# Pad rows of the expert lists: stored one by one between SyncE's loads instead of all in a row

## The chip, the cores and the metric

The kernel runs on one core of one Trainium2 chip. The metric is the device time of one launch in microseconds (us), the slowest core's, which is the only one here. SyncE (SP) does no arithmetic in this kernel: it issues nearly all plain DMAs and waits on semaphores ahead of them. GpSimd (POOL) issues the indirect ones.

## The reference: what is computed

A layer of a vision transformer with a mixture of experts, all in f32 in and out, for 16 images of 1024 patches and one class token each (16400 tokens of 256 values):

```
h = patches(x + pos_emb) @ dense_w + dense_b          # and cls_tok in front
n = layernorm(h)
h = h + (rope(n @ W_Q) @ rope(n @ W_K)^T * decay) @ (n @ W_V)
t = layernorm(h)
rw, re = top_k(softmax(t @ router_w^T), 2);  rw /= sum(rw)
for e in range(8):
    y = gelu(t @ w1[e] + b1[e]) @ w2[e] + b2[e]
    out = out + combine[:, e] * y                     # combine holds rw where e was chosen
```

Each token goes through its two best experts only, and the kernel uses that.

## The kernel before, in words

The first phase (function `phase1`) goes through 32 blocks of 512 tokens: patches, projections, retention, layer norms, router. For each token it writes a record of 272 numbers into the DRAM tensor `records` twice, once into the list of its lower-numbered chosen expert and once into that of the higher one. The place is an index computed by VectorE (DVE), and the write is an indirect DMA of GpSimd (L1351), eight per block. There are seven lists of either kind, each with its own region of DRAM.

The second phase (function `phase2`) works on tiles of 512 rows, each tile two halves of 256 rows, and each half belongs to one expert. Tiles 0 to 35 are the first half of the phase (lower lists) and write their results to the DRAM tensor `partial`; tiles 36 to 71 are the second half (higher lists), load the partial result and write the output. A list's length is not a multiple of 256, so its last half reads up to 255 rows past its end. That is what pad rows are for: for each list a block of 256 rows from the input `pads` is stored at the list's end in `records` (seven for the lower lists, seven for the higher ones) and in `partial` (seven). The ends are known only when the last token is placed: DVE writes them to `end_of` and raises `table` (L1254). SP reads an end with `values_load` (L423), a TENSOR_LOAD of one number and a few register instructions, and stores 272 KB (L428, L432) or 256 KB (L433) from DRAM to DRAM.

Per tile t of the second phase SP does this: `load_w1` (L1488) waits until the first product of tile t-2 is done (`h_mm`), reads the experts' numbers (L1452) and copies both halves' weights of 512 KB each from `every` to `w_sb`, within SBUF (L1497). `load` (L1475) waits until tile t-4's buffer is free (`t_mm`, `share_here`, `residual_done`), reads two places (L1456) and loads 2 x 272 KB of records to `x_in` (L1485). In SP's turn t stand the weights of tile t+2 and the records of tile t+4. From tile 36 on ScalarE (ACT) copies the weights (L1628), and SP loads `partial` instead (L1512). `schedule` writes turns 0 to 3 out, then a hardware loop of 7 passes of four turns, then the middle and the second half.

TensorE (PE) does in its turn t the transposes of tile t+2 (L1524), the first product of tile t+1 (L1581, the name `first` in the code) and the second product of tile t (L1602). `first` waits for `w_sb` and for DVE's `x_lo`; the second product for DVE's `g_lo` and for the buffer that DVE empties at L1726. ACT does the casts to `x_hi` and `g_hi`, the gelu and the residual (L1656); GpSimd issues the writes of the results (L1765).

The weights of tiles 0 and 1 and the records of tiles 0 to 3 are loaded at the end of the first phase already. Two waits guard the pad rows: SP waits on `pads_stored` for 10 stores at the end of turn 3 (L1552; 3 are stored early by L393 to L395), before the first tile whose rows can lie at a list's end, and for all 24 before turn 32 (L1545), where tiles of the second half are loaded first.

Of the kernel before, what the change touches and what calls it, by code (L numbers as in the profile page):

```python
# [39 lines left out]
D = 256  # L40
# [6 lines left out]
E = 8  # L47
# [12 lines left out]
STEPS = 4  # L60
# [21 lines left out]
def vit_kernel(nc, x_fm, pos_fm, dense_w, dense_b, bias_cols, cls_rows, wq, wk, wv, router_fm, w1, b1_fm, w2, b2,  # L82
               rope, mask, ident, iota, before, rows, cls_row, starts, steps, numbers, pads, out):
    records = nc.dram_tensor("records", [2 * START_A, REC], F32, kind="Internal").ap()
    partial = nc.dram_tensor("partial", [START_A + (LISTS + SPARE) * HALF, D], F32, kind="Internal").ap()

    top = ExitStack()
    with top:  # L88
        def sem(name):
            return top.enter_context(nc.semaphore(name))  # L90

        def wait(eng, s, value):

            if not isinstance(value, int) or value > 0:
                eng.wait_ge(s, value)

        def sb(name, shape, dt=F32):
            return top.enter_context(nc.sbuf_tensor(name, shape, dt))


        pair = [top.enter_context(nc.psum_tensor(f"pair{n}", [P, 2, 512], F32)) for n in range(4)]
        raw = sb("raw", [P, E, 2, KC, D])
        expert_of = sb("expert_of", [P, 2 * KIND], I32)
        record_of = sb("record_of", [P, 2 * KIND], I32)
        due_of = sb("due_of", [P, NA], I32)
        share = sb("share", [P, STEPS, TILES])
        row_of = sb("row_of", [P, STEPS, TILES], U32)
        b1_sb = sb("b1_sb", [P, E, KC])
        ident_sb = sb("ident_sb", [P, P])

        scattered = [sem(f"scattered{j}") for j in range(NJ)]
        cls_scattered, pads_stored = sem("cls_scattered"), sem("pads_stored")
        arrivals = [(s, SCATTERS * B) for s in scattered] + [(cls_scattered, 32)]
        raw_loaded, table_ready = sem("raw_loaded"), sem("table_ready")
        o_mm, placed = sem("o_mm"), sem("placed")

        tokens = phase1(nc, sem, wait, pair, raw, expert_of, record_of, due_of, b1_sb, ident_sb, scattered, cls_scattered,
                        pads_stored, raw_loaded, table_ready, o_mm, placed, records, partial, x_fm, pos_fm, dense_w, dense_b,
                        bias_cols, cls_rows, wq, wk, wv, router_fm, w1, w2, b1_fm, rope, mask, ident, iota, before, rows,
                        cls_row, starts, steps, numbers, pads)  # L120
        experts = phase2(nc, top, sem, wait, pair, raw, expert_of, record_of, due_of, share, row_of, b1_sb, ident_sb,
                         arrivals, pads_stored, table_ready, o_mm, placed, records, partial, b2, out)

        block = top.enter_context(nc.Block())

        @block.sync
        def _(sp):
            tokens.sync(sp, experts)
            experts.sync(sp)

        @block.tensor
        def _(pe):
            tokens.tensor(pe, experts)
            experts.tensor(pe)

        @block.scalar
        def _(act):
            tokens.scalar(act, experts)
            experts.scalar(act)

        @block.vector
        def _(dve):
            tables = tokens.vector(dve, experts)
            experts.vector(dve, *tables)

        @block.gpsimd
        def _(pool):
            tokens.gpsimd(pool, experts)
            experts.gpsimd(pool)


def phase1(nc, sem, wait, pair, raw, expert_of, record_of, due_of, b1_sb, ident_sb, scattered, cls_scattered, pads_stored,
# [3 lines left out]
    with ctx:  # L156
# [209 lines left out]
        def sync(sp, experts):  # L366
            early = ((h0[:, 1, 0, 0:D], cls_rows), (dense_sb[:, :, 0:D], dense_w.rearrange("(k p) n -> p k n", p=P)),
                     (router_sb[:, :, :], router_fm), (bias_cols_sb[:, :, :], bias_cols),
                     (pos_sb, pos_fm), (ident_sb[:, :], ident),
                     (query_key(qkv_sb)[:, 0, :, :], wq.rearrange("(k p) n -> p k n", p=P)),  # L370
                     (query_key(qkv_sb)[:, 1, :, :], wk.rearrange("(k p) n -> p k n", p=P)),
                     (value(qkv_sb)[:, :, 0:D], wv.rearrange("(k p) n -> p k n", p=P)), (bias_sb[:, 0:D], dense_b))
            late = ((rows_sb[:, :, :], rows), (cls_row_sb[:, :], cls_row),
                    (starts_sb[:, :], starts), (iota_sb[:, :], iota),
                    (before_sb[:, :, :], before), (rope_sb[:, :, :, :], rope), (mask_sb[:, :], mask),
                    (steps_sb[:, :], steps), (numbers_sb[:, :], numbers), (b1_sb[:, :, :], b1_fm))

            def load_x(i, j):

                wait(sp, x_hi_done, own(i, j, -1))  # L380
                wait(sp, x_lo_done, own(i, j, -1))
                sp.dma_start(x_sb[:, :, :], x_fm[bass.ds(NJ * i + j, 1)].rearrange("a p k t -> (a p) k t"))\
                    .then_inc(x_loaded, 16)

            for dst, src in early:
                sp.dma_start(dst, src).then_inc(early_loaded, 16)
            load_x(0, 0)
            for dst, src in late:
                sp.dma_start(dst, src).then_inc(loaded, 16)
            load_x(0, 1)  # L390

            spare = SPARE * HALF
            sp.dma_start(records[START_A - spare:START_A], pads[spare:2 * spare]).then_inc(pads_stored, 16)  # L393
            sp.dma_start(records[2 * START_A - spare:], pads[3 * spare:]).then_inc(pads_stored, 16)
            sp.dma_start(partial[START_A - spare:START_A], pads[0:spare, 0:D]).then_inc(pads_stored, 16)  # L395
            for e in range(E):
                for m, w in enumerate((w1, w2)):
                    sp.dma_start(raw[:, e, m, :, :], w[e].rearrange("(k p) n -> p k n", p=P)).then_inc(raw_loaded, 16)
            def turn(i, j):
                if lives(i, j, 2):  # L400
                    load_x(image(i, j, 2), j)
                if is_last(i, j):

                    sp.wait_ge(h0_mm, 2 * NB)
                    sp.wait_ge(h0_done, 2 * NB)
                    sp.wait_ge(first_ready, 2)
                    for n in range(NJ):
                        sp.wait_ge(scattered[n], SCATTERS * FIRST_FROM // NJ)
                    sp.wait_ge(cls_scattered, 32)
                    for n in range(STEPS):  # L410
                        experts.load(sp, 0, n)
                    sp.wait_ge(q_mm, 2 * NB)
                    experts.load_b2(sp)
                if is_last(i, j, -1):
                    sp.wait_ge(o_mm, 2 * NB)
                    for n in range(2):
                        experts.load_w1(sp, 0, n)

            schedule(sp, turn)

            def end(m, e, most):

                return nc.values_load(end_of[0:1, m * E + e:m * E + e + 1], engines=[sp.engine], min_val=0,  # L423
                                      max_val=most - HALF)

            sp.wait_ge(table, 2)
            for e in range(LISTS):
                sp.dma_start(records[bass.ds(end(0, e, 2 * START_A), HALF)],  # L428
                             pads[(2 * LISTS + e) * HALF:(2 * LISTS + e + 1) * HALF]).then_inc(pads_stored, 16)
            for e in range(LISTS):  # L430
                last = end(1, e + 1, START_A)
                sp.dma_start(records[bass.ds(last, HALF)], pads[e * HALF:(e + 1) * HALF]).then_inc(pads_stored, 16)  # L432
                sp.dma_start(partial[bass.ds(last, HALF)], pads[e * HALF:(e + 1) * HALF, 0:D]).then_inc(pads_stored, 16)  # L433

        def tensor(pe, experts):
            def split_product(dst, x, w, x_stationary, low_ready=None):
# [948 lines left out]
def phase2(nc, ctx, sem, wait, pair, raw, expert_of, record_of, due_of, share, row_of, b1_sb, ident_sb, arrivals,  # L1385
# [54 lines left out]
    def at(i, j, d):  # L1440

        return i + (j + d) // STEPS, (j + d) % STEPS
# [95 lines left out]
            dve.tensor_tensor(x_lo[:, j % 2, k, :], pair[0][:, k, :], x_hi[:, j % 2, k, :].bitcast(F32),  # L1538
                              ALU.subtract).then_inc(x_lo_done, 1)

    def sync(sp):
        def turn(i, j, second):
            if isinstance(i, int) and i == TURNS // 2 - 1 and j == 0:
                sp.wait_ge(table_ready, 5)
# [2 lines left out]
                load_w1(sp, *at(i, j, 2))  # L1547
            if lives(i, j, STEPS):
                load(sp, *at(i, j, STEPS), second)
            if isinstance(i, int) and i == 0 and j == STEPS - 1:  # L1550
                sp.wait_ge(table_ready, 2)
                sp.wait_ge(pads_stored, 16 * (3 + LISTS))  # L1552
                for s, count in arrivals:
                    sp.wait_ge(s, count)
# [298 lines left out]
```

## Time and profile before

| | us |
|---|---|
| median of 3 runs | 1400.76 (1400.64 to 1402.86) |
| the profiled execution | 1400.57 |
| its span, first to last instruction | 1398.6 |
| PE busy | 1295.9 (93%) |
| DVE busy | 1188.1 (85%) |
| GpSimd busy | 805.6 (58%) |
| ACT busy | 641.1 (46%) |
| mean granted TensorE clock | 0.977 of full |

The span is read in three stretches: the first phase up to about 850 us, the change of phases up to about 925 us, and the tiles of the second phase after that, 72 in all, to the end. "Idle before" in a row is time in which the engine stood still just ahead of that instruction, and what stands behind the arrow is what ended it. SPq is SyncE's queue: DMA-issuing instructions and register reads are not counted as busy, but their time on the queue is shown.

### The profile page before, as it was taken

To read this page: it belongs to the slowest core of one execution; us is meant where nothing else is said; L and a number is where in the kernel's file an instruction comes from. 1 tells how busy PE (TensorE), PEld (TensorE's weight loads), DVE (VectorE), ACT (ScalarE), POOL (GpSimd) and SP (SyncE) were. 2 spreads that over 40 slices of the span, in tenths; PEclk is the share of its full clock that TensorE was granted. 3 is DMA by queue.
4 is the path that set the end of the run, shared out by engine and by line. 5 is a ranking of instruction groups with operands and counts; after the bars stand their busy time and mean duration, and the time that the engine had idled before them with its cause. 6 is when DMAs were issued, how large, how long until landed. Compare 5 with 4: busy or idle time off the path is not lost. (4 is left out here: it accounts for less than half of the span.)

```text
span 1398.6 us, 32993 instructions
## 1 busy us (share of the span) xinstructions
PE 1295.9 (93%) x8946; PEld 1188.6 (85%) x8947; DVE 1188.1 (85%) x3452; ACT 641.1 (46%) x1273; POOL 805.6 (58%) x811
## 2 busy tenths in 40 slices
PE   5799999999999999999999986589999999999995
PEld 5688888888888888888888875589999999999995
DVE  3689999999989989999898999488888888888885
ACT  1222323223232232322323235377777798888882
POOL 1236656656666566665666657155555556566665
PEclk9899999999999999999999998799999999999998
DMA  9501211212112121121211135878888878788872
GB/s 312 161 31 48 80 62 63 78 47 84 56 63 78 47 73 67 59 82 47 74 67 60 68 124 186 285 267 299 309 294 306 298 254 246 244 240 241 250 242 97
DMA packets 84456, 209.33 MB, mean 150 GB/s; under 512 B 15856, under 2 KB 25360, under 8 KB 83728
## 3 DMA queue, kind: packets, MB, share of 16 engines
q1 hardware_dynamic: 58224, 135.20, 31.3%
q0 software_dynamic: 26176, 73.47, 13.7%
q8 instruction: 25, 0.41, 0.1%
q14 instruction: 31, 0.25, 0.1%
HBM read 97.42 MB, written 84.90 MB: 130 GB/s over the span
## 5 line engine op out<-in xcount | busy, mean ns | idle before, releaser
L1351 POOL DMA_INDIRECT records<-rec,place_of x256 | 267.1, 1043 | 116.2 <-issue 68.5
L1581 PE MATMUL pair<-x_hi,w_sb 128*128 128x256 f32 x1152 | 227.4, 290 | 14.6 <-DMA w_sb<-every 14.6
L1602 PE MATMUL pair<-every,g_hi 128*128 x1152 | 226.3, 289 | 14.7 <-DVE raw L1726 5.3
L753 ACT ACTIVATE kt_sb<-pair,key_scale 128x256 f32<-128x256 f32 x128 | 50.1, 474 | 376.7 <-PE pair L532 376.7
L1765 POOL DMA_INDIRECT partial<-raw,row_of x144 | 142.1, 987 | 138.9 <-DVE raw L1726 104.3
L1602 PEld LDWEIGHTS pair<-every,g_hi 128*128 128x128 f32 x1152 | 187.2, 194 | 21.1 <-issue 21.0
L1581 PEld LDWEIGHTS pair<-x_hi,w_sb 128*128 128x128 f32 x1152 | 186.9, 194 | 14.8 <-DMA w_sb<-every 14.8
L1765 POOL DMA_INDIRECT out<-raw,row_of x144 | 143.8, 998 | 91.7 <-DVE raw L1726 45.9
L1602 PE MATMUL pair<-every,g_lo 128*128 x576 | 165.0, 286 | 0.0
L1581 PE MATMUL pair<-x_lo,w_sb 128*128 128x256 f32 x576 | 164.2, 285 | 0.0
L1639 ACT ACTIVATE pair<-pair,b_sb 128x256 f32<-128x256 f32 x288 | 118.8, 445 | 74.8 <-PE pair L1581 59.8
L1698 DVE TENSOR_TENSOR g_lo<-pair,g_hi 128x512 fp32r<-128x512 f32 x144 | 92.8, 686 | 67.7 <-ACT g_hi L1648 65.8
L1714 DVE SCALAR_TENSOR_TENSOR raw<-b_sb,share,raw 128x256 f32<-128x256 f32 x288 | 122.6, 481 | 16.7 <-issue 16.1
L565 PE MATMUL pair<-z_sb,q_sb 128*128 128x264 f32 x512 | 134.8, 386 | 0.0
L1726 DVE SCALAR_TENSOR_TENSOR raw<-pair,share,raw 128x256 f32<-128x256 f32 x288 | 119.2, 476 | 1.3 <-PE pair L1602 1.3
L1341 POOL TENSOR_TENSOR q_sb<-by_cos,by_sin 128x512 f32<-128x512 f32 x32 | 41.3, 1289 | 124.5 <-DVE by_sin L892 124.5
L565 PEld LDWEIGHTS pair<-z_sb,q_sb 128*128 128x128 f32 x512 | 97.1, 190 | 17.4 <-issue 0.2
L1602 PEld LDWEIGHTS pair<-every,g_lo 128*128 128x128 f32 x576 | 111.9, 194 | 0.0
L1581 PEld LDWEIGHTS pair<-x_lo,w_sb 128*128 128x128 f32 x576 | 111.8, 194 | 0.0
L913 DVE SCALAR_TENSOR_TENSOR z_sb<-z_sb,pair 128x528 f32<-128x528 f32 x112 | 78.6, 702 | 37.7 <-PE pair L549 33.0
L444 PE MATMUL pair<-a_hi,qkv_lo 128*128 128x512 f32 x256 | 106.7, 417 | 1.3 <-ACT z_sb L796 0.7
L549 PE MATMUL pair<-v_sb,kt_sb 128*128 128x264 f32 x448 | 105.1, 386 | 0.6 <-ACT kt_sb L753 0.6
(202 smaller groups left out, 3260.7 us busy)
## 6 DMA issues: line engine op xcount, KB each, us to landing
x_in<-records SPq DMA_DIRECT2D x144, 272.0 KB
w_sb<-every SPq DMA_DIRECT2D x72, 512.0 KB
raw<-partial SPq DMA_DIRECT2D x72, 256.0 KB
x_sb<-x_fm SPq DMA_DIRECT2D x32, 512.0 KB, 3.6
records<-rec,place_of POOLq DMA_INDIRECT x258, 2.4
raw<-w SPq DMA_DIRECT2D x16, 256.0 KB, 6.5
records<-pads SPq DMA_DIRECT2D x2, 1904.0 KB
records<-pads SPq DMA_DIRECT2D x14, 272.0 KB
```

The lines of the kernel that those rows point to most:

```text
L444: mm = pe.matmul(dst, lhs, rhs, start=(n == 0), stop=(n == len(passes) - 1))
L549: mm = pe.matmul(pair[c % 3][:, k, 0:DX], kt_sb[:, c, k * P:(k + 1) * P], v_sb[j][:, c, :], start=True, stop=True)
L565: pe.matmul(dst, q_sb[j][:, k, c * P:(c + 1) * P], z_sb[:, j * TILES + c, k, :], start=(k == 0), stop=False)
L913: dve.scalar_tensor_tensor(z_sb[:, n + 1, :, :], z_sb[:, n, :, :], DECAY, pair[c % 3][:, :, 0:DX], ALU.mult, ALU.add).then_inc(z_done, 1)
L1351: pool.indirect_dma_start(records, bass.IndirectOffsetOnAxis(ap=place_of[:, j, n, c:c + 1], axis=0), rec[:, j, c, :], None).then_inc(scatt ...
L1581: mm = pe.matmul(hidden(j)[:, f, rows], w[:, h, k, f * P:(f + 1) * P], x[:, o, k, rows], start=(n == 0), stop=(n == 3 * KC - 1))
L1602: mm = pe.matmul(dst, x[:, o, k, c * P:(c + 1) * P], w, start=(n == 0), stop=(n == 3 * KC - 1))
L1639: act.activation(rows, rows, ACT.Gelu, bias=b1_sb[:, bass.ds(e, 1), f:f + 1].rearrange("p a n -> p (a n)"))\
L1698: dve.tensor_tensor(g_lo[:, o, f, :], hidden(j)[:, f, :], g_hi[:, o, f, :].bitcast(F32), ALU.subtract).then_inc(g_lo_done, 1)
L1714: ins = dve.scalar_tensor_tensor(begun_with[:, j, c, :], b2_e, share[:, j, c:c + 1], begun_with[:, j, c, :], ALU.mult, ALU.add)
L1726: ins = dve.scalar_tensor_tensor(y_sb[:, j, c, :], pair[2][:, c // 2, (c % 2) * D:(c % 2) * D + D], share[:, j, c:c + 1], begun_with[:, j, ...
L1765: pool.indirect_dma_start(dst, bass.IndirectOffsetOnAxis(ap=row_of[:, j, c:c + 1], axis=0), y_sb[:, j, c, :], None).then_inc(written[j], 16)
```

## The change

Before, SP stored all 21 pad blocks in a row between the first phase's code and the second's. Now it stores three of the lower lists there (lists 0 to 2). The other four lower ones follow the record loads of turns 0 to 3, one in each. The seven blocks of the higher lists go to `records` in the loop over turns 4 to 31, one in each pass behind the record load of its second turn, and the seven blocks of `partial` one in each pass behind the record load of its fourth turn, all zeros from the same place of `pads`. Each of these 14 reads its list's end for itself; before, a higher list's two stores shared one read. Both waits on `pads_stored` stay where they are and ask for the same counts.

```diff
--- before.py
+++ after.py
@@ -125,8 +125,8 @@
 
         @block.sync
         def _(sp):
-            tokens.sync(sp, experts)
-            experts.sync(sp)
+            stores = tokens.sync(sp, experts)
+            experts.sync(sp, *stores)
 
         @block.tensor
         def _(pe):
@@ -420,17 +420,26 @@
 
             def end(m, e, most):
 
-                return nc.values_load(end_of[0:1, m * E + e:m * E + e + 1], engines=[sp.engine], min_val=0,
-                                      max_val=most - HALF)
-
-            sp.wait_ge(table, 2)
-            for e in range(LISTS):
+                return nc.values_load(end_of[0:1, bass.ds(m * E + e, 1)], engines=[sp.engine], min_val=0, max_val=most - HALF)
+
+            def pad_lower(e):
+
                 sp.dma_start(records[bass.ds(end(0, e, 2 * START_A), HALF)],
                              pads[(2 * LISTS + e) * HALF:(2 * LISTS + e + 1) * HALF]).then_inc(pads_stored, 16)
-            for e in range(LISTS):
-                last = end(1, e + 1, START_A)
-                sp.dma_start(records[bass.ds(last, HALF)], pads[e * HALF:(e + 1) * HALF]).then_inc(pads_stored, 16)
-                sp.dma_start(partial[bass.ds(last, HALF)], pads[e * HALF:(e + 1) * HALF, 0:D]).then_inc(pads_stored, 16)
+
+            def pad_higher(e):
+
+                sp.dma_start(records[bass.ds(end(1, e, START_A), HALF)], pads[bass.ds((e - 1) * HALF, HALF)])\
+                    .then_inc(pads_stored, 16)
+
+            def pad_partial(e):
+
+                sp.dma_start(partial[bass.ds(end(1, e, START_A), HALF)], pads[0:HALF, 0:D]).then_inc(pads_stored, 16)
+
+            sp.wait_ge(table, 2)
+            for e in range(LISTS - STEPS):
+                pad_lower(e)
+            return pad_lower, pad_higher, pad_partial
 
         def tensor(pe, experts):
             def split_product(dst, x, w, x_stationary, low_ready=None):
@@ -1538,7 +1547,9 @@
             dve.tensor_tensor(x_lo[:, j % 2, k, :], pair[0][:, k, :], x_hi[:, j % 2, k, :].bitcast(F32),
                               ALU.subtract).then_inc(x_lo_done, 1)
 
-    def sync(sp):
+    def sync(sp, pad_lower, pad_higher, pad_partial):
+        assert TURNS // 2 - 2 == LISTS
+
         def turn(i, j, second):
             if isinstance(i, int) and i == TURNS // 2 - 1 and j == 0:
                 sp.wait_ge(table_ready, 5)
@@ -1547,6 +1558,12 @@
                 load_w1(sp, *at(i, j, 2))
             if lives(i, j, STEPS):
                 load(sp, *at(i, j, STEPS), second)
+            if isinstance(i, int) and i == 0:
+                pad_lower(LISTS - STEPS + j)
+            if not isinstance(i, int) and not second and j == 1:
+                pad_higher(i)
+            if not isinstance(i, int) and not second and j == 3:
+                pad_partial(i)
             if isinstance(i, int) and i == 0 and j == STEPS - 1:
                 sp.wait_ge(table_ready, 2)
                 sp.wait_ge(pads_stored, 16 * (3 + LISTS))
```

SP's queue where the first phase's code ends, before: the read and the two stores of the last higher list, then the weights of tile 2 (`w_sb<-every`; `every` holds all experts' weights).

```order
L423 TENSOR_LOAD end_of
L423 ISA x2
L432 ISA
L432 DMA records<-pads 16x4352
L433 ISA
L433 DMA partial<-pads 256x256
L1452 TENSOR_LOAD expert_of [waits w_lo_done,h_mm]
L1452 ISA x2
L1497 ISA
L1497 DMA w_sb<-every 128x1024
```

The same place now: the third lower list's store, and right behind it the weights of tile 2.

```order
L423 TENSOR_LOAD end_of
L423 ISA x2
L427 ISA
L427 DMA records<-pads 16x4352
L1461 TENSOR_LOAD expert_of [waits w_lo_done,h_mm]
L1461 ISA x2
L1506 ISA
L1506 DMA w_sb<-every 128x1024
L1461 TENSOR_LOAD expert_of
L1461 ISA x2
L1506 ISA
L1506 DMA w_sb<-every 128x1024
```

Of 14 reads and 21 stores ahead of tile 2's weights, 3 reads and 3 stores are left.

SP's queue in the loop, before, from the record load of a pass's second turn on to the weights of the third turn:

```order
L1456 ISA
L1456 TENSOR_LOAD record_of
L1456 ISA x2
L1485 ISA
L1485 DMA x_in<-records 128x544
L95 ISA
L1452 REGISTER_ALU [waits h_mm]
L1452 TENSOR_LOAD expert_of
L1452 ISA x2
```

The same place now:

```order
L1494 ISA
L1494 DMA x_in<-records 128x544
L423 ISA
L423 TENSOR_LOAD end_of
L423 ISA x2
L432 ISA
L432 DMA records<-pads 16x4352
L95 ISA
L1461 REGISTER_ALU [waits h_mm]
L1461 TENSOR_LOAD expert_of
```

A read of `end_of` and a store of 16 x 4352 numbers stand between the records and the next weights.

SP's queue at the loop's end, before, and what follows it, the weights in turn 32 behind the wait on `pads_stored`:

```order
L1485 ISA
L1485 DMA x_in<-records 128x544
L1464 REGISTER_ALU
L1464 COMPARE_AND_BRANCH
L1452 TENSOR_LOAD expert_of [waits h_mm,table_ready,pads_stored]
L1452 ISA x2
```

The same place now:

```order
L1494 ISA
L1494 DMA x_in<-records 128x544
L423 TENSOR_LOAD end_of
L423 ISA x2
L437 ISA
L437 DMA partial<-pads 256x256
L1473 REGISTER_ALU
L1473 COMPARE_AND_BRANCH
L1461 TENSOR_LOAD expert_of [waits h_mm,table_ready,pads_stored]
L1461 ISA x2
```

The last `partial` store is the last thing issued ahead of that wait. On the other four engines the instructions and their order are the same as before.

## Rows read from the trace of the kernel before

**Rows 1.** Timeline of PE, 838 to 935 us: start, duration, instruction, idle before.
```profile
867.95 1.07 PE L1524 MATMUL pair<-ident_sb,x_in 128*128 128x128 f32 x8
...
879.92 1.18 PE L1524 MATMUL pair<-ident_sb,x_in 128*128 128x128 f32 x8
895.67 0.58 PE L1581 MATMUL pair<-x_hi,w_sb 128*128 128x256 f32 x1 [14.57 <-DMA w_sb<-every]
```

**Rows 2.** Chain of waits, 790 to 925 us: start, duration, what.
```profile
863.47 0.88 SPq L423
...
868.63 0.53 SPq L428
...
891.64 3.98 DMA w_sb<-every
895.67 5.35 PE pair L1581 x24
...
904.76 2.88 PE pair L1581 x24
```

**Rows 3.** Timeline of SP's queue, 838 to 935 us.
```profile
858.11 5.30 SPq L1497 DMA_DIRECT2D w_sb<-every  x4
...
889.07 0.52 SPq L433 DMA_DIRECT2D partial<-pads  x1
890.41 1.75 SPq L1497 DMA_DIRECT2D w_sb<-every  x2
...
916.47 1.80 SPq L1497 DMA_DIRECT2D w_sb<-every  x2
```

**Rows 4.** Timelines of DVE and ACT: what else the work behind tile 2 waits for.
```profile
879.44 1.66 DVE L1726 SCALAR_TENSOR_TENSOR raw<-pair,share,raw 128x256 f32<-128x256 f32 x4
...
870.40 2.08 ACT L1656 ACTIVATE raw<-x_in 128x256 f32<-128x256 f32 x4
```

**Rows 5.** Stretches: length, busy PE PEld DVE ACT POOL, PEclk, DMA share, GB/s.
```profile
863.00:890.00 27.00, 14.33 (x92) 13.72 (x90) 20.75 (x47) 12.18 (x26) 13.39 (x14) 0.75 0.92 303
...
880.00:882.00 2.00, 1.10 (x9) 0.86 (x7) 1.64 (x4) 1.09 (x2) 0.09 (x1) 0.95 0.77 243
```

**Rows 6.** Reads and stores of pads (ns min/median/max); DMA landing (last number, us).
```profile
L423 SPq TENSOR_LOAD <-end_of x14: 264/352/941, 863.5 to 887.5; - x14
...
L428 SPq DMA_DIRECT2D records<-pads x7: 522/533/634, 864.8 to 874.0; - x7
...
records<-rec,place_of POOLq DMA_INDIRECT x258, 2.4
```

**Rows 7.** SP's waits, 924 to 1120 us: total, times, longest.
```profile
SPq L95 <- ACT raw L1656: 28.3, 27, 1.9
```

**Rows 8.** Timeline of SP's queue in the loop and at its end.
```profile
1019.22 1.77 SPq L1497 DMA_DIRECT2D w_sb<-every  x2
...
1115.40 1.86 SPq L1485 DMA_DIRECT2D x_in<-records  x2
1118.29 1.71 SPq L1497 DMA_DIRECT2D w_sb<-every  x2
```

**Rows 9.** Stretches in the loop, columns as in rows 5.
```profile
1023.00:1024.00 1.00, 1.00 (x11) 1.00 (x10) 1.00 (x3) 0.90 (x3) 0.00 (x0) 1.00 1.01 410
1024.00:1025.00 1.00, 0.82 (x7) 0.62 (x7) 0.82 (x2) 0.28 (x1) 0.94 (x1) 1.00 0.41 160
...
1008.00:1036.00 28.00, 27.31 (x225) 26.52 (x224) 23.67 (x57) 22.26 (x49) 15.72 (x16) 1.00 0.88 303
```

**Rows 10.** Chain of waits: first product of tile 6 and of tile 34.
```profile
929.87 2.86 PE pair L1581 x24
...
1127.98 2.86 PE pair L1581 x24
```

**Rows 11.** PE's reads of expert numbers (ns min/median/max), first and second half.
```profile
L1452 PEldq TENSOR_LOAD <-expert_of x55: 297/631/973, 924.7 to 1115.5; - x55
...
L1452 PEldq TENSOR_LOAD <-expert_of x62: 295/312/705, 1155.4 to 1355.3; - x62
```

## The prediction

> **What bounds the kernel now.** I read the page's engine rows first (PE is busy for 93% of the span), then the waits of all engines where the phases change, then PE's timeline there. The largest single stall of the second phase is one row: PE ends the transposes of tile 3 at 879.92 + 1.18 = 881.10 us and starts the first product of tile 2 at 895.67, having waited 14.57 us for `w_sb` [rows 1]. The chain of waits tells why the weights came late: SP had issued the copies of tiles 0 and 1 from 858.11 to 863.41 [rows 3] and then began at 863.47 with the first read of a list's end [rows 2]; the last of 21 stores was issued at 889.07 + 0.52 = 889.59, and only then came tile 2's two copies, from 890.41 [rows 3]. They landed 3.98 us after the second was issued, and PE went on [rows 2]. So 26.1 us of SP's queue stand in the chain here. A second cost stands behind the stall: the 24 matmuls of tile 2's first product took 5.35 us against 2.88 us for tile 3's [rows 2], at the lower of the clock's two levels (1.2 against 2.4 GHz), because PE had stood still. After that the second phase hangs on PE: from the first product of tile 6 to that of tile 34 are (1127.98 - 929.87) / 28 = 7.08 us per tile [rows 10], nearly all matmuls.
>
> **The stores that leave the queue.** Three reads and stores stay ahead. The third was issued at 868.63 + 0.53 = 869.16 [rows 2], so SP comes to tile 2's copies at 869.2 and not at 889.6, 20.4 us sooner. The wait on the first product of tile 0 is over by then: PE turned to the next transposes at 867.95 [rows 1]. Four copies with their reads took 5.30 us [rows 3], two take 2.65, so the second is issued by about 871.9. The landing of 3.98 us gives 875.9. The engines' backlog is the stricter bound: four copies of 512 KB, three stores of 272 KB, two copies more and some 12 indirect writes of 136 KB make 5.6 MB from 858.1 on, at 303 GB/s [rows 5] 18.5 us, so 876.6. PE needs the weights at 881.10. They are 4.5 us early, and the whole wait goes: -14.57.
>
> What is late next? The second product of tile 1 needs the buffer that DVE empties until 879.44 + 1.66 = 881.10 [rows 4], three microseconds before PE gets to it. The records of tile 4 wait on ACT's residual, done at 872.48 [rows 4], and stand behind tile 2's copies: issued by about 875.6, wanted at 887. A store follows (1.6 us), then tile 3's copies, issued by 880 and landed by about 884; PE wants them at 881.10 + 2.88 (product of tile 2) + 2.87 (a second product) + 0.87 (transposes), thus near 887.7. They too are covered, by 4 us.
>
> **The clock.** In 880 to 882 us the granted clock was 0.95 on average: it had come back to the upper level while PE was still working, before the stall [rows 5]. Without the stall tile 2's first product starts at 881.10 in that level and takes 2.88 instead of 5.35: -2.47. The bounds are 0 and -2.47, and I take the full value, since the row shows the level at that very time.
>
> **The wait on 10 stores at the end of turn 3.** Now the tenth store is issued just ahead of it. Landing is bounded by 2.4 us (the indirect writes, [rows 6]) and 3.98 us (copies behind a full queue, [rows 2]). Behind SP's wait stand the copies of tile 6. Before, they were issued at 916.47 [rows 3] for a product at 929.87 [rows 10]: 13.4 us, of which 4.8 to land (below) and at most 2 + 4 for store and wait. Cover is left: 0. Tables and scattered records are ready long before.
>
> **The stores in the loop.** A store with its read costs SP 0.26 to 0.94 for the read and 0.52 to 0.63 for the issue [rows 6], with some 0.45 of register work: 1.2 to 2.0 us; the first three, among heavy traffic, took (869.16 - 863.47) / 3 = 1.90. Two per pass make 2.4 to 4.0 us. SP waited 28.3 us in 28 tiles [rows 7], 4.0 us per pass of four. So the work just fits into SP's own waiting and does not lengthen its turn. It shifts loads, though. Tile 20's weights are issued from 1019.22 [rows 8]; the DMA engines are full to 1024 and at 0.41 right after [rows 9], so the copy takes some 4.8 us; the product starts at 929.87 + 14 x 7.075 = 1028.9 [rows 10]. That leaves 4.9 us of cover. A store ahead uses 2.0 us of SP and 272 KB / 303 GB/s = 0.9 us of the engines, together 2.9: covered, and SP's waits win it back over the next two tiles. The DMA share rises from 0.88 by 528 KB in 8.5 MB, a sixteenth, to 0.94 [rows 9].
>
> The Trainium skill, DMA: Bandwidth & Descriptors, section Queues, rings and completion order, says that each DMA engine takes a queue's descriptors in ring order. By that rule a weight copy cannot overtake the store ahead of it, and the store's 0.9 us is to be added, as above; it is the rule behind the first rival below.
>
> **The wait on all 24 stores before turn 32.** The last store goes out right before it. SP's records there were issued until 1115.40 + 1.86 = 1117.26 and tile 34's weights from 1118.29 [rows 8]. Now: 1117.26, 1.2 to 2.0 for the store, 2.4 to 3.98 to land, about 1 for the next read: 1121.9 to 1124.2, which is 3.6 to 5.9 us late against 4.9 us of cover. Cost 0 to 1.0 us; I take 0, as more than half of that span lies under the cover.
>
> **PE's own reads.** Before each second product PE reads two experts' numbers; they take 631 ns at the median in the first half and 312 in the second, 973 at most [rows 11]. The longer ones fall together with heavy copies within SBUF. When a store pushes a copy back by 2 to 3 us, more of it can meet these reads, on 14 tiles: from 14 x 2 x (0.312 - 0.631) = -8.9 us to 14 x 2 x (0.973 - 0.631) = +9.6 us. Copy and read mostly meet already, so I take a value near zero, 0.1 us per tile: +1.4.
>
> **The sum.** 1400.57 - 14.57 - 2.47 + 1.4 = 1384.93 us for the profiled execution (span 1398.6, with 1.97 around it). The median of the runs is 0.19 above that execution: 1385.1 us. All other engines' orders are unchanged, and the second half is a chain on PE that shifts as a whole.
>
> **Rivals.**
> 1. The first half gives much of it back, as SP or its DMA ring becomes the bound. For it: SP's waits of 4.0 us per pass are no larger than the dearest two stores, and reads lengthen with traffic. If 16 reads per pass each take 0.1 us longer, 1.6 x 7 = 11.2 us, less the cover of 4.9 leaves 6.3: 1391.4. If each of the 14 stores' 0.9 us came on top of PE's path, 12.6 us: 1397.7. Against: the cover of 4.9 us per tile. Sign in the trace: PE waits on `w_sb` in the loop.
> 2. Tile 2's weights are still late, behind the three stores, or the clock stays low: up to 3 us of wait and 2.47 of clock return, 1388 to 1390.6. Against: 4.5 us of cover.
> 3. Slower than before: PE's reads of expert numbers grow to their worst on all 32 tiles of the first half from tile 4 on, since SP's loads now come later within a tile for good. 32 x 2 x 0.342 = 21.9 us, more than the 17.04 gained: 1405.6. It decides from 0.53 us per tile on. Against: stores run from DRAM to DRAM, and the median read of 631 ns is well below the worst, though copies within SBUF already run in every tile.
> 4. The stall stays, since something else holds tile 2's copies: 1400.8. The copies' other conditions (weights split, tile 0's product) were over at 867.95 at the latest, so there is little room for it.
> 5. More is gained, as shifted copies free PE's reads: down to 1381, half the bound of 8.9 us.
>
> **How the numbers follow.** Forecast 0.66, rival 1 0.17, rival 2 0.06, rival 3 0.03, rival 4 0.03, rival 5 0.05. The likeliest is 1385.1, with its own range 1382.5 to 1389. To hold 8 in 10 the range takes in rivals 2 and 5 and the lower part of rival 1: 1381 to 1393. A difference of 0.2% (2.8 us) is about what a measurement of this kernel tells from none: faster 0.94, same 0.03, slower 0.03.
>
> **What would show it.** The profile after should have PE start tile 2's first product within 1 us of the transposes of tile 3 (near 881) and take 2.9 us for it; SP should issue tile 2's copies from 870 on; in the loop SP's waits for the residual should fall from 28 us to below 6, with no wait of PE on `w_sb` above 1 us; turn 32's wait should cost PE nothing; the tile period should stay at 7.1 us. The prediction is wrong if PE waits on `w_sb` anew anywhere, or if the period in the first half rises by more than 0.15 us.

## The result, and the profile after

The changed kernel takes 1388.36 us at the median (1384.25 to 1388.84, 4 runs) against 1401.67 us for the kernel before (1400.64 to 1402.86, 4 runs): a ratio of 0.9898, 95% interval 0.9877 to 0.992. The interval lies below 1, so the kernel is faster, by 1.0%. The time is within the forecast's range of 1381 to 1393 and 3.3 us above the forecast of 1385.1. That forecast was counted from 1400.76 us for the kernel before, and this one is compared with 1401.67: the gain is 13.3 us, where 15.7 were forecast. The profiled execution took 1388.84 us with a span of 1386.9 us, 11.7 less than 1398.6. Five more runs of the same kernel on another occasion gave 1387.14 us (1382.0 to 1391.55), ratio 0.9889, interval 0.9872 to 0.9905.

Lines 1456, 1485, 1497, 1581, 1602 and 1656 of the kernel before are 1465, 1494, 1506, 1598, 1619 and 1673 now; the first lower stores are at L427, the loop's at L432 and L437. The chain of waits of the kernel after, 855 to 1140 us, answers to [rows 2] and [rows 10]; columns are start, duration, what.

```profile
875.27 5.38 PE pair L1619 x24
880.65 0.87 PE pair L1533 x8
881.53 2.88 PE pair L1598 x24
...
888.16 2.88 PE pair L1598 x24
...
913.79 2.87 PE pair L1598 x24
...
1094.20 2.88 PE pair L1598 x24
...
1106.07 4.50 DMA partial<-pads
1112.82 3.67 DMA w_sb<-every
1116.53 3.15 PE pair L1598 x24
```

Tile 2's first product starts right behind the transposes, 14.1 us earlier than in [rows 2], and takes 2.88 us instead of 5.35: the 14.57 us of [rows 1] are gone, and the product runs at the upper level of the clock. The row above it differs too: the second product of tile 0 took 5.38 us, where it had taken 4.34 (from 875.58 to 879.92). From tile 6 at 913.79 to tile 31 at 1094.20 are 7.216 us per tile, where it had been 7.07. And a new link stands in the chain near the end of the first half: a store of pads, its landing, tile 34's weights, PE.

SP's queue in the timeline of the kernel after, which answers to [rows 3] and [rows 8]:

```profile
864.48 4.25 SPq L427 DMA_DIRECT2D records<-pads  x3
869.81 1.98 SPq L1506 DMA_DIRECT2D w_sb<-every  x2
...
1106.07 0.62 SPq L437 DMA_DIRECT2D partial<-pads  x1
1111.35 1.95 SPq L1506 DMA_DIRECT2D w_sb<-every  x2
```

Tile 2's copies go out from 869.81, 20.6 us sooner. Before turn 32 SP stands still between the last store and tile 34's weights. SP's waits from 904 to 1110 us (total, times, longest), which answer to [rows 7]:

```profile
SPq L95 <- ACT raw L1673: 10.1, 15, 1.1
SPq L1503 <- DMA partial<-pads: 3.6, 1, 3.6
```

SP still waits for ACT in 15 turns, 10.1 us in all, so it is not the bound of the loop. The two lines of L1598 and L1619 below are PE's first and second product. PE's waits from 850 us on, and PE's reads of expert numbers from 911 to 1106 us (ns min/median/max), which answer to [rows 1] and [rows 11]:

```profile
PE pair L1619 <- issue: 9.5, 18, 0.8
...
PE pair L1598 <- DMA w_sb<-every: 1.2, 1, 1.2
```
```profile
L1461 PEldq TENSOR_LOAD <-expert_of x54: 294/872/1000, 914.5 to 1103.4; - x54
```

The one wait on weights left is 1.2 us for tile 34's, which SP issues behind the wait on all 24 stores ahead of turn 32. "issue" ahead of L1619 is time in which PE's sequencer reads the experts' numbers, and such a read now takes 872 ns at the median, 631 before.

**Where the 11.7 us come from.** Starts of the first products, from PE's timeline: tile 0 to tile 6 take 50.50 us, 66.27 before (-15.8); tile 6 to 31 take 7.216 x 25 instead of 7.068 x 25 (+3.7); tile 31 to 35 29.22 instead of 28.37 (+0.9); from there to the end -0.2; and tile 0 itself started 0.3 us sooner. Together -11.7.

### The profile page after: what moved, and what is told of

Its sections match the earlier page's. It is cut to its first block and busy times, and to the rows that moved or that the text cites. A ratio compares the mean times of both kernels' runs of the same rounds, so it can differ in the third digit from the quotient of the medians.

```text
span 1386.9 us, 33028 instructions
## 1 busy us (share of the span) xinstructions
PE 1293.7 (93%) x8946; PEld 1186.9 (86%) x8947; DVE 1188.2 (86%) x3452; ACT 639.8 (46%) x1273; POOL 806.9 (58%) x811
## 5 line engine op out<-in xcount | busy, mean ns | idle before, releaser
L1619 PE MATMUL pair<-every,g_hi 128*128 x1152 | 225.7, 289 | 18.9 <-issue 9.5
L1598 PE MATMUL pair<-x_hi,w_sb 128*128 128x256 f32 x1152 | 225.5, 289 | 1.2 <-DMA w_sb<-every 1.2
L1619 PEld LDWEIGHTS pair<-every,g_hi 128*128 128x128 f32 x1152 | 187.3, 194 | 24.9 <-issue 24.6
L1598 PEld LDWEIGHTS pair<-x_hi,w_sb 128*128 128x128 f32 x1152 | 185.3, 192 | 1.5 <-DMA w_sb<-every 1.5
L1619 PE MATMUL pair<-every,g_lo 128*128 x576 | 164.8, 286 | 0.0
L1598 PE MATMUL pair<-x_lo,w_sb 128*128 128x256 f32 x576 | 163.4, 284 | 0.0
L1619 PEld LDWEIGHTS pair<-every,g_lo 128*128 128x128 f32 x576 | 112.0, 194 | 0.0
L1598 PEld LDWEIGHTS pair<-x_lo,w_sb 128*128 128x128 f32 x576 | 110.9, 193 | 0.0
```

The source lines that it names most:

```text
L1598: mm = pe.matmul(hidden(j)[:, f, rows], w[:, h, k, f * P:(f + 1) * P], x[:, o, k, rows], start=(n == 0), stop=(n == 3 * KC - 1))
L1619: mm = pe.matmul(dst, x[:, o, k, c * P:(c + 1) * P], w, start=(n == 0), stop=(n == 3 * KC - 1))
```

## The experiments

The kernels share the code up to tile 0's first product, and yet it starts anywhere from 861.5 to 864.9 us in the profiled executions. Differences of 1 to 3 us are therefore read from within the second phase. One row per kernel: from tile 0's first product to tile 6's, the period from tile 6 to 31, tile 31 to tile 35, from tile 0's first product to the end of the span, and the median of PE's reads from 925 to 1105 us.

| kernel | tile 0 to 6, us | period, us | 31 to 35, us | to the end, us | PE's read, ns |
|---|---|---|---|---|---|
| before | 66.27 | 7.068 | 28.37 | 535.2 | 631 |
| after | 50.50 | 7.216 | 29.22 | 523.9 | 878 |
| after_again | 49.58 | 7.235 | 31.77 | 526.1 | 874 |
| lower_only | 65.88 | 7.073 | 28.34 | 534.7 | 672 |
| lower_first | 52.96 | 7.096 | 32.59 | 526.8 | 685 |
| reads_only | 67.31 | 7.179 | 28.32 | 538.8 | 842 |
| stores_only | 67.99 | 7.150 | 28.00 | 538.5 | 757 |
| turn_earlier | 49.61 | 7.219 | 28.38 | 522.2 | 836 |
| before_records | 49.25 | 7.158 | 28.51 | 520.7 | 835 |
| before_records_2 | 49.97 | 7.161 | 28.13 | 521.0 | 780 |
| both_moves | 49.21 | 7.198 | 28.23 | 521.3 | 812 |
| pool_stores | 49.58 | 7.224 | 31.95 | 524.4 | 774 |
| pair_once | 49.77 | 7.056 | 28.88 | 518.9 | 589 |
| pair_behind | 50.43 | 7.040 | 28.25 | 518.5 | 575 |

**lower_only**: four lower stores in turns 0 to 3, all others in front.

```diff
             for e in range(LISTS - STEPS):
                 pad_lower(e)
+            for e in range(1, LISTS + 1):
+                pad_higher(e)
+                pad_partial(e)
```

> One part alone: the seven lower lists' stores as in the changed kernel (three ahead, four in turns 0 to 3), the fourteen others all in a row behind the first three, as before; nothing in the loop. Theory (the early gain is SP's queue ahead of tile 2's weights; the loop's cost is separate): SP comes to tile 2's copies about 15 us later than in the changed kernel, near 884, PE waits about 9 us for w_sb and loses the clock again (2.5 us), while the tile period returns to 7.07 and turn 32 costs nothing: about 1388.4 + 9 + 2.5 - 3.7 - 1.2 = 1395. Rival (the first half's longer period comes from the earlier start or another phase of the loads, not from the loop's stores): the period stays at 7.2 and the time is near 1399.

1398.87 us against 1401.6 for before, ratio 0.9984 (0.9974 to 0.9994), where 1395 was expected. The period is back at 7.07 and tile 31 to 35 at 28.3, as the theory has it. The size was wrong: each of the fourteen stores reads for itself here, which is seven reads more than before, and they ate what the four moved stores had saved. SP's queue in its timeline:

```profile
889.05 0.54 SPq L437 DMA_DIRECT2D partial<-pads  x1
890.42 1.77 SPq L1509 DMA_DIRECT2D w_sb<-every  x2
```

Tile 2's copies go out at 890.42, at the same place as in [rows 3], and PE waits 12.9 us. So neither the loop's stores nor the earlier start are in this run, and its period cannot tell theory from rival. The runs below can: with the late start the period is 7.15 and 7.18 (stores_only, reads_only), with the early one it is 7.04 to 7.06 (the pairs). The earlier start is not what makes it longer.

**lower_first**: all seven lower stores in front, the loop as in the changed kernel.

```diff
-            for e in range(LISTS - STEPS):
+            for e in range(LISTS):
                 pad_lower(e)
...
-            if isinstance(i, int) and i == 0:
-                pad_lower(LISTS - STEPS + j)
```

> The other way round: all seven lower stores in a row ahead of tile 2's weights, the loop's stores as in the changed kernel. Theory: seven reads and stores end near 874.5, tile 2's copies land near 881, just when PE wants them, so at most 1 us of wait and the same time as the changed kernel within 2 us (1387 to 1390). Rival (the early wait is set by the DMA engines' backlog rather than by SP's queue): four stores more of 0.9 us each delay the landing by 3.6 us over that, PE waits 3 to 5 us and 1391 to 1394 follows.

1387.0 us (1382.75 to 1392.09), ratio 0.9884 (0.9864 to 0.9904). PE waits 1.8 us for tile 2's weights, nearer to the theory's bound of 1 than to the rival's 3 to 5, and the median is the changed kernel's. It is not free, though. PE's wait was followed by the lower clock (granted 0.50 from 884 to 887 us), and from tile 0 to 6 this kernel takes 52.96 us, 2.5 more than the changed one. Two things were not expected. The period is 7.096, with the same loop code that gives 7.216 and 7.235 in two executions of the changed kernel (for the likely reason see PE's reads, below). And the wait before turn 32 is much dearer. Its chain:

```profile
1106.77 4.36 DMA partial<-pads
1113.12 3.99 DMA w_sb<-every
1117.16 5.49 PE pair L1596 x24
```

PE waited 3.34 us for tile 34's weights and did that product in 5.49 us, at the lower clock. The stretch from tile 31 to 35 is 4.2 us longer than before.

**reads_only**: the kernel before, two more reads by SP in every second turn, no store.

```diff
+            if not isinstance(i, int) and not second and j % 2 == 1:
+                for h in range(2):
+                    record(sp, i, j, h, 2 * START_A)
```

> The kernel before with two more reads of a number by SP behind the record loads of every second turn of the loop, and no store: SP's time of the stores (about 1.5 us) without their traffic. Theory (PE's reads of expert numbers get longer because the weight copies come later within the tile and meet them): the median of PE's reads rises from 631 ns towards 870 and the period from 7.07 to about 7.2, time about 1401.7 + 3.7 = 1405. Rival (the stores' traffic on the DMA engines does it): the period stays within 0.03 of 7.07 and the time is the same as before.

1404.0 us, ratio 1.0014 (1.0004 to 1.0024); period 7.179, PE's reads 842 ns. SP's time alone, with not one byte more on the DMA engines, gives three quarters of the loss of the changed kernel's loop. SP's waits for ACT from 912 to 1120 us fell from 30.2 to 17.3 us.

**stores_only**: the kernel before, fourteen stores to a spare tensor, no read.

```diff
+            if not isinstance(i, int) and not second and j == 1:
+                spare_record(i)    # scratch[i * HALF ...] <- pads[0:HALF]
+            if not isinstance(i, int) and not second and j == 3:
+                spare_partial(i)   # scratch2[i * HALF ...] <- pads[0:HALF, 0:D]
```

> The kernel before with fourteen stores more in the loop, of the same sizes at the same places as in the changed kernel, but to a spare tensor at a computed row, so without a read of end_of: the traffic with about 0.65 us of SP's time. Theory (shift of the copies): the period rises by 0.03 to 0.07, since SP's wait of 1.0 us per tile takes up most of the shift: 1402.5 to 1403.7. Rival (traffic): the period rises by the full 0.15 us to 7.2 and the time to 1405 or more.

1403.49 us, ratio 1.0013 (1.0003 to 1.0023); period 7.150, PE's reads 757 ns. The period rises by 0.08, just above the theory's 0.03 to 0.07 and about half of the rival's 0.15; the time is within the theory's 1402.5 to 1403.7. SP's waits for ACT fell here as well, to 16.7 us, so this run does not have the traffic without SP's time. Neither claim fits alone: each of the two ingredients takes time of SP, and with each PE's reads get longer.

**after_again** is the changed kernel, beside the next three.

> The changed kernel once more, on the chip and in the rounds of the three below. The median should be 1386 to 1389; its executions should spread by 4 to 8 us, against 2 to 3 us for the kernel before, if the wait before turn 32 costs PE a different amount each time (theory: 1.2 us in the profile at hand, up to 6 with the lost clock). If the spread is as small as before's, that theory is wrong.

1387.14 us, spread over 9.6 us (1382.0 to 1391.55); before spread over 3.1 us beside it. In the profiled execution, the slowest of the five, SP waited 4.6 us for the last store and PE 2.1 us for the weights, and tile 31 to 35 took 3.4 us more than before.

**turn_earlier**: the loop's stores one turn earlier.

```diff
-            if not isinstance(i, int) and not second and j == 1:
+            if not isinstance(i, int) and not second and j == 0:
                 pad_higher(i)
-            if not isinstance(i, int) and not second and j == 3:
+            if not isinstance(i, int) and not second and j == 2:
                 pad_partial(i)
```

> The changed kernel with the loop's two stores one turn earlier in each pass (behind the record loads of the first and third turn), so that the last one has a turn of 7 us to land before the wait at turn 32. Theory (that wait costs 1.2 us and more): PE waits for nothing at turn 32, the time falls by 1 to 4 us against the changed kernel run beside it, to 1384 to 1387, and the executions spread less. Rival (the wait is covered on most executions and the loop is all): the same median within 0.5 us.

The wait is gone, on SP and on PE, tile 31 to 35 takes 28.38 us, and the spread shrinks to 2.3 us (1387.73 to 1390.02). The median did not fall as expected: 1388.87 us. In the profiled execution the second phase is 1.7 us shorter than in the changed kernel's (522.2 against 523.9), but its first phase ended 1.8 us later. So it is shown that the store's place makes the wait; a gain in the median is not.

**before_records**: each store between the tile's weight copies and its record load.

```diff
             if lives(i, j, 2) and not is_second(*at(i, j, 2), second):
                 load_w1(sp, *at(i, j, 2))
+            (the three conditions with their stores)
             if lives(i, j, STEPS):
                 load(sp, *at(i, j, STEPS), second)
-            (the three conditions with their stores)
```

> The changed kernel with every store that stood behind a record load put ahead of it, between the tile's weight copies and its record load, in turns 0 to 3 and in the loop. There SP waits for ACT's residual anyway, 1.0 us per tile, so the store's 1.5 us should delay the next weight copies by 0.5 us and not by 1.5. Theory (PE's reads are stretched by late weight copies): the median of PE's reads falls from 872 ns back to 650 to 750 and the period from 7.22 to 7.10, 2 to 3 us less; the wait at turn 32 is short too, as a record load follows the last store: 1384 to 1386. Rival (traffic stretches the reads): no change of the period, and the time within 1 us of the changed kernel's.

1385.25 us (1384.13 to 1386.9), 521 us from the first product to the end. The period falls to 7.158, half of the way that was expected, and PE's reads to 835 ns, less than expected. **before_records_2** repeats it:

> The run before_records once more, beside the two others: stores between the weight copies and the record load. From the first product to the end it should again take some 521 us and the median should lie between 1384 and 1387; a phase of 524 us or more would mean that its lead over the changed kernel was chance.

1387.52 us (1386.57 to 1388.43), half a microsecond above the expected top; the phase and the period repeat (521.0 us, 7.161). The lead over the changed kernel is 3 us in the profiles and not clear in the medians.

**both_moves**: before_records with the loop's stores in the first and third turn.

> Both edits together: stores ahead of the record loads, and in the loop in the first and third turn. If the two gains are separate: 1 to 4 us for turn 32 and 2 to 3 us for the loop, 1382 to 1385. If before_records alone has already freed turn 32, the same as before_records within 0.5 us.

1386.19 us, phase 521.3 us: the same as before_records within what can be told, so that edit alone had freed turn 32.

**pool_stores**: the loop's stores by GpSimd, with a semaphore of their own.

```diff
+    def gpsimd(pool, pad_higher, pad_partial):
...
+            if not isinstance(i, int) and not second and j == 0:
+                pad_higher(i)
+            if not isinstance(i, int) and not second and j == 2:
+                pad_partial(i)
```

> The changed kernel with the loop's fourteen stores and their reads issued by GpSimd, behind its result writes of the first and third turn of each pass, on a semaphore of their own; SyncE's loop is then as in the kernel before. Same bytes on the same DMA engines, none of SP's time. Theory (SP's time shifts the weight copies and that stretches PE's reads): SP's wait for the residual is back at 28 us, PE's reads at 630 to 680 ns, the period at 7.07 to 7.09, and from the first product to the end 3 us less than in the changed kernel, if the wait before turn 32 stays short. Rival (traffic): the period stays at 7.15 or more.

1389.24 us, ratio 0.991 (0.9894 to 0.9927). The theory fell here, and the rival's period of 7.15 or more came. SP's waits in the loop, 912 to 1120 us:

```profile
SPq L95 <- ACT raw L1679: 25.1, 27, 1.8
SPq L95 <- DMA partial<-pads: 6.9, 1, 6.9
```

SP has nearly all its free time back, 25.1 us in 27 turns, and the period is still 7.224. So it need not be SP's time: the stores' traffic does it as well, or what they do to GpSimd's writes. The two were not separated. GpSimd's last store comes later than SP's would, SP waits 6.9 us for it and PE 2.8 us.

**pair_once**: before_records with both stores of a list behind one read, in the second turn.

```diff
             def pad_higher(e):
-                sp.dma_start(records[bass.ds(end(1, e, START_A), HALF)], ...
+                last = end(1, e, START_A)
+                sp.dma_start(records[bass.ds(last, HALF)], ...
+                sp.dma_start(partial[bass.ds(last, HALF)], pads[0:HALF, 0:D])...
```

> Stores ahead of the record loads as in the run before_records, but both stores of a list together behind one read, once per pass in its second turn: 7 reads of SP fewer, and two turns for the last store to land. If SP's time counts, the period is below that run's 7.16, at 7.11 to 7.14, and the time 0.5 to 1.5 us less; if traffic counts, a double burst is no better, and the period is 7.16 or more.

1385.68 us (1384.28 to 1386.59), ratio 0.9891 (0.9874 to 0.9907). The period is 7.056, below the expected 7.11 to 7.14, and 518.9 us from the first product to the end. **pair_behind** has the same pair behind the record load:

> Pairing alone: both stores of a list behind one read, once per pass, at the changed kernel's place behind the record load of the second turn; the four lower stores behind the record loads too. In the run pair_once pairing and place were changed together. If pairing does it (one tile in four disturbed instead of two, seven reads fewer), the period stays below 7.12 and PE's reads below 700 ns. If the place ahead of the record load does it, the period is 7.16 or more. The wait before turn 32 should cost PE nothing in either case.

1386.07 us (1383.1 to 1387.31), ratio 0.9894 (0.9877 to 0.991); period 7.040, 518.5 us. Pairing does it, not the place. The same bytes pass in the same loop, and the period is no longer than the 7.068 of the kernel before. A pair also saves one read of SP per pass; what that alone gives was not tried. PE's waits there, 925 to 1105 us, and its reads, 911 to 1106:

```profile
PE pair L1615 <- issue: 4.3, 11, 0.8
PE pair L1594 <- DMA w_sb<-every: 1.3, 3, 0.6
```
```profile
L1459 PEldq TENSOR_LOAD <-expert_of x56: 298/578/1029, 913.9 to 1105.0; - x56
```

The pair uses the cover up to its end: PE waits for weights three times, by 0.6 us at most. PE's reads are shorter than in the kernel before. In the profiles these two have the shortest second phase, 5 us below the changed kernel's and about 2 us below before_records'. Their medians of 1385.7 and 1386.1 lie below the changed kernel's 1387.1 and 1388.4, but the intervals of the ratios overlap, and before_records had 1385.25 in its first four runs. A best version is not shown.

## Why the prediction was right, and which steps missed

**The wait at tile 2: as forecast.** Copies issued from 869.8, no wait, nothing else late behind it; tiles 3 to 5 show no wait on weights or records.

**The clock: 2.47 forecast, 1.4 net.** The product of tile 2 took 2.88 us as forecast. But tile 0's second product, before any of the gain, lost 1.04 us. In both kernels PE had just waited 3.7 us for DVE. In the kernel before, the clock fell only when that product had run for 1.2 us; in this execution it was down when the product began. It came back at nearly the same time in both, soon after 880 us. The product's start, before and after:

```profile
875.00:876.00 1.00, 0.42 (x3) 0.43 (x4) 1.00 (x3) 1.00 (x3) 0.30 (x1) 1.00 1.14 392
...
874.00:876.00 2.00, 0.73 (x3) 0.74 (x4) 2.00 (x4) 2.00 (x6) 0.96 (x1) 0.50 0.93 301
```

The rest of it and the stretch from 880 to 882 us, after, which answer to [rows 5]:

```profile
876.50:881.10 4.60, 4.60 (x26) 4.60 (x26) 3.91 (x12) 1.23 (x3) 0.00 (x0) 0.58 0.85 312
880.00:882.00 2.00, 2.00 (x18) 2.00 (x18) 0.99 (x4) 0.81 (x2) 0.00 (x0) 0.90 0.99 363
```

The granted clock is the third number from the end: 1.00 at the product's start before and 0.50 after. From 880 to 882 us it is 0.90 of full where it had been 0.95. In before_records the whole stretch from tile 0 to 6 is 17.0 us shorter than before, the forecast sum of 17.04. So the step's full size occurs, and an execution can give back a microsecond of it.

**PE's reads in the loop: the term that was mis-sized.** The forecast took 0.1 us on each of 14 tiles, 1.4 us, within bounds of -8.9 and +9.6. It is 0.148 x 25 = 3.7 us in 25 tiles. The reason given, that copy and read mostly meet already, was wrong. Before each second product PE reads twice. Take the reads from 925 to 1105 us that begin 1.25 to 3.75 us after SP began to issue a tile's two weight copies. In the kernel before they are 28 of 50, with a median of 905 ns, and the others take 477. In the changed kernel they are 38 of 50, with 892 ns against 333. So about one of a tile's two reads met the copies, and in the changed kernel both do on many tiles. The chain shows one tile of either kind.

```profile
978.14 2.86 PE pair L1598 x24
981.00 0.76 issue
981.76 3.13 PE pair L1619 x24
984.89 0.87 PE pair L1533 x8
985.77 2.87 PE pair L1598 x24
988.63 0.05 issue
988.68 3.14 PE pair L1619 x24
```
```profile
977.15 1.76 SPq L1506 DMA_DIRECT2D w_sb<-every  x2
...
983.11 1.75 SPq L1506 DMA_DIRECT2D w_sb<-every  x2
```

Behind a store SP issued copies at 977.15, 4.6 us ahead of the second product at 981.76, and PE lost 0.76 us in its reads; the next copies, at 983.11, are 5.6 us ahead of theirs, and 0.05 us are lost. The pattern repeats through most of the loop. In tiles 6 to 30 of the kernel before, 21 of 25 second products begin at least 5.2 us after their copies' issue, and PE stands still for 0.21 us ahead of each. In the changed kernel 9 do so. 13 begin 4.2 to 5.2 us after it, and PE loses 0.61 us ahead of each; all in all it loses 9.4 us where it had lost 5.1, which covers the 3.7.

Copies that come later still cost nothing again. In lower_first 9 of the 25 tiles, most of them late in the loop, have them less than 3.5 us ahead, and in pair_behind 14. PE stands still for 0.05 us there. One such tile of lower_first, SP's copies and PE's second product without idle time:

```profile
1080.54 1.78 SPq L1506 DMA_DIRECT2D w_sb<-every  x2
...
1083.04 0.38 PE L1617 MATMUL pair<-every,g_hi 128*128 x1
```

This is the likely reason for the period of 7.096 in lower_first, and for the pairs that cost nothing: a moderate delay costs most. reads_only, which adds no bytes, fits: 13 tiles at 4.2 to 5.2 us, 0.41 us on each. It is read from the timelines, and no run sets the delay by itself. pool_stores does not fit: 24 of its tiles have the copies 5.2 us or more ahead, and PE still loses 0.36 us on each. Why SP falls behind in lower_first and not in the changed kernel stays open.

**The wait before turn 32: cover taken too large.** The forecast had SP come to tile 34's weights 3.6 to 5.9 us late against 4.9 us of cover, and took a cost of 0. SP's last record load ended at 1105.26 and the weights went out at 1111.35, 6.09 us later, where it had been 1.03 [rows 8]: 5.1 us late, within those bounds. The store took 4.50 us from the start of its issue to its landing. The cover was 3.9 us and not 4.9. Without the delay the weights would have gone out some 9.0 us before PE wanted them, which was 9.7 in the kernel before, and from the start of their issue to their landing they took 5.1 us, not 4.8. PE waited 1.2 us.

Other executions lost more. In after_again and lower_first PE waited 2.1 and 3.3 us, the clock fell behind it (granted 0.50 from 1120 and from 1117 to 1122 us), and the stretch cost 3.4 and 4.2 us. This may explain the spread of 4.6 to 9.6 us; with the store a turn earlier the wait was gone and the spread 2.3. It is not shown: four or five runs each are few, pool_stores spread over 1.8 us with a wait of 2.8 in its profile, and pair_behind over 4.2 without this wait.

**SP's free time.** Forecast to fall below 6 us, it fell to 10.1. The stores fitted, as the step on the loop said. SP never became the bound, and PE waited for no weights in the loop, the first rival's sign. Its effect, less gain in the first half, did come, by the longer reads.

**The prediction's own test.** It called itself wrong if PE waited on `w_sb` anew anywhere, or if the period in the first half rose by more than 0.15 us. The first happened, with 1.2 us for tile 34. The second did not quite, with 0.148. So the large step, the queue ahead of tile 2, came as described, and the small terms behind it were all too favourable; their sum stayed inside the range.

In the sum: -14.57 - 2.47 + 1.4 = -15.6 forecast for the span, -11.7 measured. The difference is 1.0 from the clock, 2.3 from PE's reads and 0.9 from turn 32, less 0.3 elsewhere.

The first rival put up to 12.6 us on PE's path, 0.9 for each store in the loop. In pair_once the same 14 stores stand in SP's queue among the copies, and the period is 7.056, below the 7.068 of the kernel before; in pool_stores they stand in another queue, and it is 7.224. The Trainium skill, DMA: Bandwidth & Descriptors, section Queues, rings and completion order, says that each DMA engine takes a queue's descriptors in ring order, and that a later one may still finish its write before an earlier one. So the prediction's "cannot overtake" follows from it for a copy's start only, and the two runs show no cost of that order to PE.

## What to carry to other kernels

A row of small DMAs on a queue costs its issue time to the first urgent transfer behind it; three stores in front instead of 21 ended the longest stall of the second phase. What is moved into a loop can cost more by the loads that it shifts than by its bytes: two stores in two turns cost 0.7 to 4.2 us over the loop in three executions, the same two in one turn nothing. So look where the shifted transfers meet other engines' reads. And a wait on a transfer that was issued just before it holds up the whole queue, here by 3.5 to 6.9 us; let one turn lie between.

## What the runs showed of the hardware

A read of one number from SBUF by PE's sequencer took 294 to 1000 ns in the loop of the changed kernel. Reads that began 1.25 to 3.75 us after SP began to issue two copies within SBUF took 892 ns at the median, the others 333; in the kernel before, 905 and 477. A store of 256 KB from DRAM to DRAM right behind a record load took 4.36, 4.50 and 5.48 us from the start of its issue to its landing, in three executions. A wait of PE of 1.2 us before tile 34 left its product at 3.15 us. One of 2.1 us was followed by 4.29 us and one of 3.3 by 5.49, both at the lower clock in part or whole. A wait of 1.8 us at tile 2 in lower_first was followed by the lower clock as well.
